# A graph network on one core: ids spread by TensorE, 2048-byte pieces of x and h, four output buffers in the first stage, and rows waited for by tile

## The chip, the cores and the metric

The kernel runs on one core of a Trainium2 chip. The metric is the device time of one execution in microseconds (us), lower is better. The kernel before took 2767.56 us, the median of three runs (2763.9 to 2769.71 us).

The engines have short names in the profile: PE is TensorE (PEld its weight loads), DVE is VectorE, ACT is ScalarE, POOL is GpSimd and SP is SyncE. A q behind a name means the engine's queue of instructions that are not counted as busy. SP issues the plain DMAs, POOL the indirect ones (gathers and scatters of rows by an index).

## What is computed

There are 50,000 nodes with 128 features each and 12,500 edges, sorted by their destination. Three layers of message passing with batch norm over all nodes are followed by a linear layer over the four node states, a layer norm, one graph convolution and a second layer norm:

```
h = x
for l in range(3):
    msg = relu(h[src] + edge_attr)
    agg = segment_sum(msg, dst, n)
    z = (1.0 + eps[l]) * h + agg
    u = z @ W1[l] + b1[l]
    u = gamma[l] * (u - u.mean(0)) * rsqrt(u.var(0) + 1e-5) + beta[l]
    h = relu(relu(u) @ W2[l] + b2[l])
y = concat(x, h1, h2, h3) @ lin_w + lin_b
x = layernorm(x + y)
h = x @ W.T
out = layernorm(x + segment_sum(h[src], dst, n) + h)
```

All values are float32. The destinations are the squares of evenly drawn numbers, so low node numbers have many edges and high ones few. For these inputs edge tile 95 ends at node 48,287, tile 96 at node 49,277 and tile 97 at node 49,988.

## The kernel before

**Tiling.** The nodes are cut into 98 groups of 512 (`GROUPS`; 128 partitions with 4 rows each), two groups making a pair of 1024 nodes (`PAIRS`, 49). The edges are cut into 98 tiles of 128 (`TILES`). Gathers of source rows come in chunks whose sizes stand in `SIZES` (seven tiles each, and 4, 2 and 1 at the end), destination rows in 14 chunks of `CT` = 7 tiles.

**Stage one of a layer** runs over steps s. In step s, PE multiplies group s of h (or x) with itself (`gram_sums`, for the variance of the batch norm), and tile t = s - `LEAD` of the messages with `eq` (`sum_tile`). `eq[:, t, :]` holds a 1 where two edges of tile t have the same destination, so the product gives each edge the sum of its destination. `inject` on DVE carries the running sum of a destination into the first edge of the next tile, which makes the tiles a chain. POOL gathers h[src] into `got` (`gather_src`, three buffers) and the destination rows of Z into `hd` (`gather_dst`). DVE adds the edge attributes (`add_edge_attr`), ACT applies the relu (`relu_msg`), ACT copies the tile's sums (`copy_total`), DVE adds them to `hd` (`add_total`). At the end POOL writes the changed rows into Z (`put_rows`), 98 scatters in order.

**Stage one of layer 0** does more in each step: DVE scales x to z (`scale_x`) and SP stores it (`store_z`); PE transposes x (`transpose_x`), ACT copies it (`copy_xT`), PE multiplies it with the first linear block (`linear_x`), DVE adds the bias (`add_y0`) and SP stores y0 (`store_y0`). Both kinds of store have two buffers, `z_new` and `row`; `scale_x(g)` waits for the store of z of group g - 2, `add_y0(g)` for the store of y0 of group g - 2. `eq` is made in this stage: SP copies the destination ids to all partitions (`broadcast_ids`, 14 DMAs of 448 KB), and DVE compares them tile by tile (`compare`, seven compares and three small copies for each chunk). The tables that order the later stages are computed on DVE in step 49 (`order_tables`).

**Stage two of a layer** goes over the groups: load z, transpose, W1, batch norm and relu (`relu_u` on ACT), W2, relu (`relu_h` on ACT), transpose back, and stores of h, of its transpose and of the next layer's z. SP loads the first pair of z when the scatters that touch it are done; for the first pair these are chunks 0, 1 and 2, which are 21 scatters. In the last layer the linear layer and the layer norm take the place of the stores of h. During stage two POOL gathers the destination rows of the next layer chunk by chunk; a chunk waits until the pair that holds its last destination is stored. Chunk 13 (tiles 91 to 97) therefore waits for the last pair, and POOL's source gathers of the next stage stand behind it.

**The final stage** goes over the groups and the edge tiles side by side, two tiles for each group from group 3 on (`final_steps`), and POOL first writes the out rows of the edges when the groups are stored (`put_out`).

**Order.** Each engine's instructions are written out in a fixed order and run in that order. Engines meet through semaphores. SP's DMAs are issued in order too, each after its own waits.

## Time and profile before

| | |
|---|---|
| median of three runs | 2767.56 us |
| the profiled execution | 2772.2 us, its span 2770.4 us |
| mean granted PE clock | 0.944 of full |
| busy: PE, PEld, DVE, ACT, POOL | 86%, 62%, 44%, 46%, 44% of the span |
| moved by DMA | 615.71 MB in 478,666 packets, mean 222 GB/s |

By the trace the program falls into these stretches: stage one of layer 0 until about 398 us, then 21 scatters until 428 us; stage two of layer 0 until 862 us; stage one of layer 1 and its scatters until 1046 us; stage two until 1479 us; stage one of layer 2 until 1655 us; stage two with the linear layer until 2333 us; the final stage until the end.

Busy shares are means over stretches with different limits, and each stretch is read for itself. A row of the chain of waits says what the end of the stretch was waiting for at that time; a row of idle time says how long an engine stood still and what let it go on.

### The profile page before, as it was taken

Reading aid. Unit: us, or ns where it says so; the run is one execution under the profiler, and the core shown is the slowest. Engines: PE = TensorE matmul, PEld = TensorE weight load, DVE = VectorE, ACT = ScalarE, POOL = GpSimd, SP = SyncE. Lnnn points to the kernel's source line nnn. Section 1 sums busy time; section 2 is a strip of 40 time slices with the busy share of each in tenths; the row PEclk is TensorE's granted clock in tenths of the full one; section 3 lists DMA queues with packets and bytes.
Section 4 is the critical chain, followed back from the end, with each engine's and each line's share of the span. In section 5 each row is a group of like instructions: output and inputs, shape, how many; then the busy total and the mean of one; then the engine's idle time right before and its main releaser. Section 6 shows DMA issues by size and latency. Waiting matters only on the chain.

```text
span 2770.4 us, 45549 instructions
## 1 busy us (share of the span) xinstructions
PE 2373.2 (86%) x13073; PEld 1720.5 (62%) x13073; DVE 1223.1 (44%) x4746; ACT 1277.7 (46%) x2483; POOL 1210.4 (44%) x1201
## 2 busy tenths in 40 slices
PE   4788887999997988999997989999999997666653
PEld 4787784555555984555555875666666665655553
DVE  3655562333332552333332552444444444566664
ACT  0222234666663335666662324444444443466674
POOL 6655527742123777741114777712111112567311
PEclk8989998999998988999999989999999998888998
DMA  7888966887777966887778966766666665444464
GB/s 229 266 270 253 284 202 200 294 280 250 259 255 240 266 179 222 292 273 257 250 260 244 266 171 210 241 206 212 203 201 212 197 208 166 124 130 144 132 205 133
DMA packets 478666, 615.71 MB, mean 222 GB/s; under 512 B 54619, under 2 KB 245134, under 8 KB 478422
## 3 DMA queue, kind: packets, MB, share of 16 engines
q1 hardware_dynamic: 440790, 540.70, 60.5%
q0 software_dynamic: 37632, 72.11, 9.1%
q8 instruction: 110, 1.80, 0.3%
q14 instruction: 134, 1.10, 0.1%
HBM read 335.13 MB, written 282.50 MB: 223 GB/s over the span
## 4 chain that ended last, share of the span: by engine, by line
PE 62%; DVE 9%; issue 9%; DMA 8%; POOL 4%; ACT 4%; SPq 3%; POOLq 0%; DVEq 0%; ACTq 0%
PE ps L953 17%; PE ps L947 16%; PE ps L972 7%; PE ps L877 5%; PE ps L939 4%; DMA y_rows<-row 3%; PE ps L961 3%; DMA z<-z_rows 3%; PE ps L915 3%; POOL z_rows L475 2%; PE ps L1018 2%; DVE ystat L776 2%; PE ps L1029 2%; ACT row L1146 1%; DVE ea L613 1%
## 5 line engine op out<-in xcount | busy, mean ns | idle before, releaser
L467 POOL DMA_INDIRECT hd<-z_rows,dst_i x294 | 293.4, 998 | 990.9 <-DMA z_rows<-z_new 908.9
L947 PE MATMUL ps<-zT,w 128*128 128x512 f32 x1176 | 558.6, 598 | 4.2 <-ACT zT L1077 4.2
L953 PE MATMUL ps<-vT,w 128*128 128x512 f32 x1176 | 553.3, 593 | 0.0
L1084 ACT ACTIVATE vT<-ps,bn_bias,bn_scale 128x512 f32<-128x512 f32 x588 | 457.1, 777 | 70.0 <-PE ps L947 46.3
L1099 ACT ACTIVATE hT<-ps,b_c 128x512 f32<-128x512 f32 x294 | 202.0, 687 | 619.5 <-PE ps L953 619.5
L684 DVE COPY row<-ps 128x512 f32<-128x512 f32 x196 | 135.6, 692 | 618.0 <-PE ps L961 618.0
L947 PEld LDWEIGHTS ps<-zT,w 128*128 128x128 f32 x1176 | 224.5, 191 | 286.3 <-issue 279.2
L877 PE MATMUL ps<-xg 128*128 128x129 f32 (+1 forms) x2352 | 327.8, 287 | 27.9 <-DMA xg<-h_rows 27.9
L475 POOL DMA_INDIRECT z_rows<-hd,put_i x294 | 287.8, 979 | 106.4 <-issue 98.8
L877 PEld LDWEIGHTS ps<-xg 128*128 128x128 f32 (+1 forms) x2352 | 304.2, 203 | 28.8 <-DMA xg<-h_rows 28.8
L953 PEld LDWEIGHTS ps<-vT,w 128*128 128x128 f32 x1176 | 200.8, 191 | 140.5 <-issue 140.5
L939 PEld LDWEIGHTS ps<-ident,z 128*128 128x128 f32 x1176 | 145.7, 143 | 208.1 <-issue 124.7
L450 POOL DMA_INDIRECT got<-h_rows,src_i x196 | 224.4, 1145 | 59.7 <-issue 58.5
L939 PE MATMUL ps<-ident,z 128*128 128x128 f32 x1176 | 180.8, 277 | 43.7 <-DMA z<-z_rows 43.2
L1071 ACT ACTIVATE tot<-ps,rep_c 128x128 f32<-128x128 f32 x294 | 108.3, 369 | 177.3 <-DVE ea L626 165.3
L895 PE MATMUL ps<-lin,zT 128*128 128x128 f32 x784 | 117.3, 296 | 84.9 <-DVE row L604 84.6
L626 DVE SCALAR_TENSOR_TENSOR ea<-ps,cont,ea 1x128 f32<-1x128 f32 x291 | 98.6, 339 | 206.5 <-PE ps L915 162.8
L1077 ACT COPY zT<-ps 128x512 f32<-128x512 f32 x294 | 169.2, 575 | 42.0 <-PE ps L939 41.6
L1055 ACT COPY zT<-ps 128x512 f32<-128x512 f32 x98 | 57.1, 583 | 266.3 <-PE ps L886 266.3
L691 DVE RECIPROCAL ystd<-ystd 128x4 f32<-128x4 f32 x98 | 17.4, 178 | 351.9 <-ACT ystd L1103 351.9
L1010 PE MATMUL ps<-ident,z 128*128 128x128 f32 x392 | 65.5, 293 | 125.1 <-ACT vT L1139 114.9
L450 POOL DMA_INDIRECT got<-in_x,src_i x98 | 107.1, 1092 | 129.6 <-DVE ea L613 103.4
(139 smaller groups left out, 3986.6 us busy)
## 6 DMA issues: line engine op xcount, KB each, us to landing
z_rows<-z_new SPq DMA_DIRECT2D x392, 256.0 KB
z<-z_rows SPq DMA_DIRECT2D x392, 256.0 KB
h_cols<-hT SPq DMA_DIRECT2D x196, 256.0 KB, 2.7
h_rows<-row SPq DMA_DIRECT2D x196, 256.0 KB
xg<-h_rows SPq DMA_DIRECT2D x196, 256.0 KB
y_rows<-row SPq DMA_DIRECT2D x98, 256.0 KB
got<-h_cols SPq DMA_DIRECT2D x98, 256.0 KB, 2.7
ea<-h_cols SPq DMA_DIRECT2D x98, 256.0 KB, 3.2
```

The costliest lines, as they stand in the source:

```text
L450: pool.indirect_dma_start(got[k][:, u, :], None, rows, bass.IndirectOffsetOnAxis(src_i[:, t:t + 1], 0), bounds_check=rows.shape[0] - 1, oo ...
L467: pool.indirect_dma_start(hd[:, t, :], None, rows, bass.IndirectOffsetOnAxis(dst_i[:, t:t + 1], 0), bounds_check=rows.shape[0] - 1, oob_is ...
L475: pool.indirect_dma_start(Z_flat, bass.IndirectOffsetOnAxis(put_i[:, t:t + 1], 0), hd[:, t, :], None, bounds_check=NODES - 1, oob_is_err=F ...
L684: dve.tensor_copy(row[k][:, :, :], psR[:, :].rearrange("p (r d) -> p r d", d=D)).then_inc(row_up, 1)
L877: last = pe.matmul(psG[:, 0:D + 1], xg[q][0:parts, r, 0:D], xg[q][0:parts, r, 0:D + 1], start=g == 0 and r == 0, stop=g == GROUPS - 1 and ...
L939: last = pe.transpose(psZ[:, r * P:(r + 1) * P], z[q][:, r * D:(r + 1) * D], ident[:, :])
L947: pe.matmul((psU0, psU1)[c][:, :], w1[:, c * D:(c + 1) * D], zT[n % 2][:, :], start=True, stop=True).then_inc(u_up, 1)
L953: last = pe.matmul(psH[:, :], w2[:, c, :], vT[n % 2][:, c, :], start=c == 0, stop=c == 1)
L972: last = pe.matmul(psL[g % 2][:, r * D:(r + 1) * D], cols[:, r * P:(r + 1) * P], lin[:, y, :], start=y == 1, stop=y == LAYERS)
L1077: act.copy(zT[n % 2][:, :], psZ[:, :]).then_inc(zT_up, 1)
L1084: act.activation(vT[n % 2][:, c, :], (psU0, psU1)[c][:, :], ACT.Relu, bias=bn_bias[:, c:c + 1], scale=bn_scale[:, c:c + 1]).then_inc(v_up, 1)
L1099: act.activation(hT[n % 2][:, :], psH[:, :], ACT.Relu, bias=b2_c[:, :]).then_inc(hT_up, 1)
```

## The change

- **Ids.** `broadcast_ids` and its 14 DMAs are gone. PE spreads the ids of four tiles at a time with four transposes of a column that is read 128 times (`spread_ids`, one call in each of the first 25 steps), and DVE compares four tiles in one instruction that reads the result from PSUM.
- **x and h in 2048-byte pieces.** The buffers `xg` had 132 floats for each row, with a 1 behind the 128 features, so that the products with themselves gave the sums too. They now have 128, a load is one piece of 2048 bytes for each partition instead of four of 512, and the sums come from ACT (`accum_out` on `copy_xT` and `relu_h`) and one reduction on DVE (`sum_h`).
- **Four output buffers in stage one of layer 0** for each of z and y0: `z_new` and the two halves of `vT[0]`, `row` and `hT`. The stores have semaphores of their own, and what uses these buffers next waits for them.
- **Rows of the last two dst chunks waited for by tile**: each of the tiles 84 to 97 waits for the pair of its own last destination.
- **First src chunks of 2 and 5 tiles** instead of one of 7, and `LEAD` is 6 instead of 10.

```diff
-LEAD = 10
+LEAD = 6
-SIZES = [7] * 13 + [4, 2, 1]
+SIZES = [2, 5] + [7] * 12 + [4, 2, 1]
...
-        xg = bufs("xg", [P, R, D + 4], XS)
+        xg = bufs("xg", [P, R, D], XS)
...
+        y0_out = row + [t[:, :].rearrange("p (r d) -> p r d", d=D) for t in hT]
+        z0_out = z_new + [vT[0][:, c, :].rearrange("p (r d) -> p r d", d=D) for c in range(2)]
...
                 for t in range(c * CT, (c + 1) * CT):
+                    by_tile = c >= CHUNKS - 2
+                    if l and (by_tile or t == c * CT):
+                        last = t if by_tile else (c + 1) * CT - 1
+                        need = pool.value_load(reach[0:1, last:last + 1], min_val=16, max_val=16 * PAIRS)
+                        for kk in range(2):
+                            pool.wait_ge(z_stored[kk], need + 16 * PAIRS * (l - 1))
...
                 for c in range(NSC):
                     gather_src(l, c)
-                    if l == 0 and c + 1 < CHUNKS:
-                        gather_dst(0, c + 1)
+                    if l == 0 and 1 <= c < CHUNKS:
+                        gather_dst(0, c)
...
-            def compare(c):
-                lo = c * CT
-                dve.wait_ge(bc_in[c % 4], 16 * (c // 4 + 1))
-                for t in range(lo, lo + CT):
-                    last = dve.tensor_scalar(eq[:, t, :], flat[:, t * P:(t + 1) * P], dst_c[:, t:t + 1], None, ALU.is_equal)
+            def compare(j):
+                lo, hi = 4 * j, min(4 * j + 4, TILES)
+                dve.wait_ge(ids_spread, j + 1)
+                mine = dst_c[:, lo:hi].unsqueeze(2).to_broadcast([P, hi - lo, P])
+                dve.tensor_tensor(eq[:, lo:hi, :], psR[:, 0:(hi - lo) * P].rearrange("p (t e) -> p t e", e=P), mine, ALU.is_equal).then_inc(eq_up, 1)
...
             def scale_x(g):
-                k = g % 2
+                k = g % OS
                 dve.wait_ge(x_in[g % XS], 16 * (g // XS + 1))
-                dve.wait_ge(z_stored[k], 16 * (g // 2))
+                dve.wait_ge(z0_stored[k], 16 * (g // OS))
...
+            def spread_ids(j):
+                pe.wait_ge(lin_up, 1)
+                pe.wait_ge(eq_up, j)
+                for t in range(4 * j, min(4 * j + 4, TILES)):
+                    last = pe.transpose(psR[:, (t % 4) * P:(t % 4 + 1) * P], dst_s[:, t:t + 1].to_broadcast([P, P]), ident[:, :])
+                last.then_inc(ids_spread, 1)
...
-                act.copy(zT[g % 2][:, :], psX[:, :]).then_inc(xT_up, 1)
+                if g < GROUPS - 1:
+                    act.activation(zT[g % 2][:, :], psX[:, :], ACT.Copy, accum_out=h_sums[:, g:g + 1]).then_inc(xT_up, 1)
```

SP's queue at the start of the program, behind the loads of the ids, before:

```order
L275 DMA xg<-in_x 128x4x128
L246 DMA eq<-in_dst 128x896
...
L275 DMA xg<-in_x 128x4x128 x2
L251 DMA w<-in_L_gnn_W 128x256
L252 DMA w<-in_L_gnn_W 128x2x128
...
L257 DMA b_c<-in_L_gnn_b 128x1
L286 DMA ea<-in_edge_attr 128x7x128 x3
...
L292 DMA z_rows<-z_new 128x512
```

and now:

```order
L272 DMA xg<-in_x 128x512 x5
L248 DMA w<-in_L_gnn_W 128x256
L249 DMA w<-in_L_gnn_W 128x2x128
...
L254 DMA b_c<-in_L_gnn_b 128x1
L283 DMA ea<-in_edge_attr 128x2x128
L283 DMA ea<-in_edge_attr 128x5x128
L283 DMA ea<-in_edge_attr 128x7x128
...
L289 DMA z_rows<-z_new 128x512
```

The broadcasts of ids (`eq<-in_dst`, four of them ahead of the first store of z) are gone, each load of x is a plain block of 128 x 512, and the first three loads of edge attributes carry 14 tiles instead of 21.

PE in the first steps of stage one of layer 0, about the first tile (`ps<-ea,eq` is `sum_tile`, `ps<-xg` `gram_sums`, `ps<-lin,zT` `linear_x`), before:

```order
L886 MATMUL ps<-ident,xg 128x128 x4
L877 MATMUL ps<-xg 128x129 x4
L895 MATMUL ps<-lin,zT 128x128 x4
L915 MATMUL ps<-ea,eq 128x128
L886 MATMUL ps<-ident,xg 128x128 x4
```

and now:

```order
L896 MATMUL ps<-ident,dst_s 128x128 x4
L904 MATMUL ps<-ident,xg 128x128 x4
L888 MATMUL ps<-xg 128x128 x4
L913 MATMUL ps<-lin,zT 128x128 x4
L933 MATMUL ps<-ea,eq 128x128
L896 MATMUL ps<-ident,dst_s 128x128 x4
```

Four transposes of ids stand in each of the first 25 steps, between the tile and the transposes of x, and the products with themselves are one column narrower.

POOL where stage two of layer 0 ends and stage one of layer 1 begins, before:

```order
L458 TENSOR_LOAD reach
L458 ISA x2
L460 REGISTER_ALU
L467 DMA hd<-z_rows,dst_i 128x128 x7
L450 DMA got<-h_rows,src_i 128x128 x98
L475 DMA z_rows<-hd,put_i 50176x128 x98
```

and now:

```order
L467 DMA hd<-z_rows,dst_i 128x128
L463 TENSOR_LOAD reach
L463 ISA x2
L467 DMA hd<-z_rows,dst_i 128x128
L446 DMA got<-h_rows,src_i 128x128 x98
L475 DMA z_rows<-hd,put_i 50176x128 x98
```

Where one load of `reach` and one wait stood ahead of seven gathers, each of the last fourteen gathers has its own.

## Rows read from the trace of the kernel before

**Rows 1.** The page's head: span, busy shares, DMA packets.

```profile
span 2770.4 us, 45549 instructions
DMA packets 478666, 615.71 MB, mean 222 GB/s; under 512 B 54619, under 2 KB 245134, under 8 KB 478422
```

**Rows 2.** Idle time by releaser, 0 to 430 us: engine line, waited for, us, times, longest.

```profile
PE ps L895 <- DVE row L604: 84.6, 48, 13.6
DVE row L604 <- DMA y_rows<-row: 59.2, 34, 4.4
```

**Rows 3.** The chain of waits, layer 0's stage one: start us, us, what.

```profile
26.62 1.77 SPq L246
28.44 0.55 SPq L275
29.03 7.32 DMA z_rows<-z_new
```

**Rows 4.** DVE in order of time, from 30 us: start us, us, instructions [idle before].

```profile
36.45 0.49 DVE L598 TENSOR_SCALAR z_new<-xg,self_w 128x512 f32<-128x512 f32 x1 [13.39 <-DMA z_rows<-z_new]
47.24 0.54 DVE L598 TENSOR_SCALAR z_new<-xg,self_w 128x512 f32<-128x512 f32 x1
231.29 4.07 DVE L578 SCALAR_TENSOR_TENSOR put_need_f<-pair_end_f,first_id,put_need_f 1x49 f32<-1x49 f32 x14
```

**Rows 5.** Line 598 (`scale_x`): duration min/median/max, first and last start.

```profile
L598 DVE TENSOR_SCALAR z_new<-xg,self_w x98: 467/470/690, 17.7 to 394.2; 128x512 f32<-128x512 f32 x98
```

**Rows 6.** By stretch, all engines: us, PE, PEld, DVE, ACT, POOL busy, PEclk, DMA share, GB/s.

```profile
30.00:398.00 368.00, 286.81 (x2248) 277.86 (x2249) 214.00 (x619) 91.74 (x196) 196.86 (x185) 0.91 0.85 268
300.00:340.00 40.00, 31.12 (x265) 30.15 (x266) 23.26 (x60) 11.27 (x24) 22.68 (x23) 1.00 0.94 297
430.00:860.00 430.00, 425.36 (x1566) 230.67 (x1567) 130.97 (x194) 266.32 (x392) 163.21 (x166) 0.99 0.77 261
900.00:980.00 80.00, 74.29 (x651) 72.95 (x650) 47.12 (x170) 26.47 (x61) 63.23 (x56) 1.00 0.98 266
```

**Rows 7.** By stretch, line 604 alone (`add_y0`, one a step): us, DVE, PEclk, share, GB/s.

```profile
320.00:340.00 20.00, 4.10 (x6) 1.00 0.95 298
360.00:380.00 20.00, 4.72 (x7) 1.00 0.82 271
```

**Rows 8.** The chain of waits, one step of layer 0's stage one.

```profile
387.44 0.44 PE ps L886 x4
...
390.13 0.44 PE ps L886 x4
```

**Rows 9.** POOL in order of time, layer 1's stage one.

```profile
865.38 0.99 POOL L467 DMA_INDIRECT hd<-z_rows,dst_i  x1 [38.39 <-DMA z_rows<-z_new]
874.49 0.99 POOL L450 DMA_INDIRECT got<-h_rows,src_i  x1 [0.31 <-issue]
...
1016.90 1.06 POOL L475 DMA_INDIRECT z_rows<-hd,put_i  x1 [0.30 <-issue]
```

**Rows 10.** The chain of waits where layer 1's stage two begins.

```profile
1043.17 2.24 DMA z_rows<-hd,put_i
1046.22 2.71 DMA z<-z_rows
```

**Rows 11.** Line 458 (the load of `reach`): duration min/median/max.

```profile
L458 POOLq TENSOR_LOAD <-reach x42: 284/529/1167, 513.6 to 2278.4; - x42
```

**Rows 12.** PE in order of time, start of the final stage.

```profile
2350.35 0.63 PE L1010 MATMUL ps<-ident,z 128*128 128x128 f32 x4 [1.56 <-ACT vT L1139]
2356.45 0.80 PE L915 MATMUL ps<-got,eq 128*128 128x128 f32 x2 [5.47 <-DMA got<-z_rows,src_i]
```

**Rows 13.** Costliest groups of ACT in stage two: busy, mean ns of one.

```profile
L1084 ACT ACTIVATE vT<-ps,bn_bias,bn_scale 128x512 f32<-128x512 f32 x588 | 457.1, 777 | 70.0 <-PE ps L947 46.3
L1099 ACT ACTIVATE hT<-ps,b_c 128x512 f32<-128x512 f32 x294 | 202.0, 687 | 619.5 <-PE ps L953 619.5
L1077 ACT COPY zT<-ps 128x512 f32<-128x512 f32 x294 | 169.2, 575 | 42.0 <-PE ps L939 41.6
```

More of the change, by code:

```diff
@@ L431, in _ @@
                                      pattern=[[-1, P]], channel_multiplier=1))
-            for q in range(XS):
-                after(pool.memset(xg[q][:, :, D:D + 1], 1.0))
             for q in range(TS):
@@ L876, in gram_sums @@
                 for r in range(R):
-                    last = pe.matmul(psG[:, 0:D + 1], xg[q][0:parts, r, 0:D], xg[q][0:parts, r, 0:D + 1],
-                                     start=g == 0 and r == 0, stop=g == GROUPS - 1 and r == R - 1)
+                    first, final = g == 0 and r == 0, g == GROUPS - 1 and r == R - 1
+                    rows = h_in[q][0:parts, r * D:(r + 1) * D]
+                    last = pe.matmul(psG[:, 0:D], rows, rows, start=first, stop=final)
                 last.then_inc(gram_mm, 1)
+            def spread_ids(j):
[4 more added lines that the diff above has]
+                last.then_inc(ids_spread, 1)
             def transpose_x(g):
@@ L980, in _ @@
                         sum_tile(l, t, ea)
+                    if l == 0 and s < FOURS:
+                        spread_ids(s)
                     if l == 0 and s < GROUPS:
```

155 lines of the change are left out of this document (85 added, 70 removed).

## The prediction

> **What bounds the kernel now.** I read the page first, then the chain of waits to find the stretches, then each stretch by its busy time, its waits and its timeline.
>
> The span is 2770.4 us [rows 1]. The stages two of layers 0 and 1 belong to PE: from 430 to 860 us it is busy for 425.36 of 430.00 us, with DMA at a share of 0.77 [rows 6]. The change touches only ACT's `relu_h` there. What it touches lies in stage one of layer 0 and in the seams between the stages.
>
> In stage one of layer 0 PE stands still. It waited 84.6 us for `row` before line 895, and DVE itself waited 59.2 us for stores of y0 [rows 2]. A step needs 2.69 us of PE where nothing holds it (from the transposes at 387.44 to those at 390.13, [rows 8]). The 98 calls of `scale_x` run from 17.7 to 394.2 us [rows 5], which is 3.8 us a step. Two output buffers let a step start only when the store of two steps back has landed, and that took 7.32 us for the first [rows 3]. DMA is the next limit: 297 GB/s at a share of 0.94 between 300 and 340 us [rows 6], with six calls of `add_y0` in 20 us, 3.3 us a step [rows 7].
>
> At the start of stage one in layers 1 and 2 and of the final stage, POOL decides. In layer 1 it begins the last seven destination gathers at 865.38, when the last z is stored, the source gathers at 874.49, and the scatters at 1016.90 [rows 9]; the last of the 21 scatters that stage two needs is issued at 1043.17, and z is loaded at 1046.22 [rows 10]. Between 874.49 and 1016.90 lie 98 gathers, 1.45 us each, and the rows show no wait but for the issue [rows 9], so what is taken off in front comes off the end.
>
> **The change part by part.** Sums are made against the profiled execution, 2772.2 us, with its span of 2770.4; it lies 4.6 us above the median of the three runs, and I take these 4.6 us off at the end.
>
> *Start of layer 0.* SP reached the first store of z at 29.03. Of what stood ahead of it four broadcasts go; the last took SP 1.77 us [rows 3], and the other three are alike at some 0.6 us each by the chain's one load of x at 0.55 [rows 3], so about 3.6 us: the store is issued at 25.4 and lands 7.3 us later, at 32.7. Before, step 2 waited for this landing (36.45, [rows 4]); with four buffers step 4 does, which began at 47.24 [rows 4]. So step 4 begins at 32.7, 14.5 us earlier. Less may be queued ahead (broadcasts and 7 tiles of attributes go), which I leave in the range.
>
> *The other 93 steps of layer 0.* Bytes of a step: x, z and y0 at 256 KB, and attributes, source and destination rows at 64 KB each, 0.983 MB in all. At 297 GB/s these are 3.31 us, as counted above, and at a full share 3.11 us. The loads of x change from 512 to 2048 bytes a piece. Where nearly all pieces have 512 bytes (layer 1, 900 to 980 us), 266 GB/s fill a share of 0.98, a rate of 271; where they have 2048 (430 to 860 us), 261 GB/s fill 0.77, a rate of 339 [rows 6]. For 0.262 MB that is 0.967 against 0.773 us, 0.19 us less: 2.92 us a step, and 3.11 at the share of 0.94. PE needs 2.69 us, so DMA sets the pace: 93 x 3.11 = 289 us. PE transposes four tiles of ids in 21 of these steps, each 0.44 us (the price of four transposes of x, [rows 8]): 3.13 us of PE, about DMA's pace, and I add 4 us for steps in which both are late. DVE's compare of 128 x 512 out of PSUM costs what `add_y0` does, 4.10/6 = 0.68 us [rows 7], and DVE's old compares go; its 214 busy us of 368 [rows 6] hide it, and without cover it would be 25 x 0.68 = 17 us. The tables still hold DVE for 4.07 us [rows 4], no longer a small thing when DMA has no slack: 3 us. So step 97 scales x at 32.7 + 289 + 4 + 3 = 329 instead of 394.2: **65 us**. The last scatters hang on that step's store, so this comes through whole.
>
> The ends for this term: if the bytes keep the mean rate of the whole stretch, 268 GB/s [rows 6], a step is 3.67 us and the term 394 - (32.7 + 341 + 4) = 16 us; if DMA never binds, the pace is that of 360 to 380 us, 2.86 us [rows 7], and the term 394 - (32.7 + 266 + 9) = 86 us, 9 being the ids' transposes in full.
>
> A rule that speaks against the pieces: by the Trainium skill, "DMA: Bandwidth & Descriptors" (Specifications), a transfer reaches line rate from 512 bytes on. The two shares above speak against it here. By that rule the 0.19 us a step would not come, and the time would be 2704 us instead of 2685 (the second rival below).
>
> *Waits by tile.* Only tiles 96 and 97 end in the last pair, so two gathers instead of seven stand behind the last store. Seven gathers took 874.49 - 865.38 = 9.11 us [rows 9], 1.30 each: 6.5 us off, in layer 1 and again in layer 2. Between 96 and 97 POOL loads a value, 529 ns by the median [rows 11], with two more instructions: 0.7 us on. Net 5.8 x 2 = **11.6 us**. Tile 95 ends in pair 47, stored two groups earlier, time enough for one gather.
>
> *First chunks of 2 and 5, LEAD 6.* In layers 1 and 2 POOL issues the same 98 gathers, so splitting the first chunk moves PE's first tile and not the scatters: 0. Six products instead of ten stand ahead of the first tile; the four others fall among later tiles, whose chain ends before the scatters. If that cover is gone it costs 4 x 0.9 us a layer.
>
> *Final stage.* PE waited 5.47 us for the first chunk at 2356.45 [rows 12]. Five destination and five source gathers less stand ahead of its first tile, 13 us, so the wait goes: **5.5 us**; the groups' own chain is late next.
>
> *ACT's sums and `sum_h`.* The trace has no ACT instruction with an accumulator. In stage two a group costs ACT 2 x 0.777 + 0.687 + 0.575 = 2.82 us [rows 13] of 430/98 = 4.39. From below nothing can be gained, since PE is busy. From above it costs nothing until it adds more than 1.57 us a group. I take 0, by the plain `relu_h` row. The narrower products and `sum_h` are below 1 us.
>
> Sum: 65 + 11.6 + 5.5 = 82 us. 2772.2 - 82 = 2690, less 4.6: **2685 us**.
>
> **The rivals.**
>
> *PE sets the pace.* DMA ran above 297 GB/s at times and a step is paced by PE and its chain at 2.86 us: the term is 86, the sum 103, the time 2664. For it speaks that the share falls to 0.82 at 360 to 380 us with seven steps in 20 us [rows 7]; against it that POOL's gathers had ended by then.
>
> *The pieces bring nothing.* 3.31 us a step: 93 x 3.31 = 308, the term 394 - (32.7 + 308 + 7) = 46, the sum 63, the time 2704. It is also what comes if the four buffers only lengthen the queues. For it speaks that 0.94 was reached with stores still waiting; against it the two rates of [rows 6].
>
> *DMA keeps its mean rate.* At 268 GB/s the term is 16, the sum 33, the time 2735. Then the waits for y0 were a sign of full queues and not of too few buffers. Against it stand 40 us at 297 GB/s with the same mix.
>
> *The gathers are hidden.* If stage one of layers 1 and 2 and the final stage end by another chain, 17 of the 82 us stay: 2702. The unbroken row of POOL instructions speaks against it. In this way the waits by tile would not do what they say.
>
> *Slower: ACT's accumulator.* If it lengthens `relu_h` by more than 1.57 us, ACT becomes the bound of the 196 groups of layers 0 and 1. It outweighs the 82 us from 1.57 + 82/196 = 1.99 us on; at 2.3 us it costs 0.73 x 196 = 143 us, for 2685 + 143 = 2828. An operation of 0.687 us would have to take 3 us.
>
> **How the numbers follow.** The forecast (2673 to 2697) has 0.49, PE's pace 0.17, pieces that bring nothing 0.15, the mean rate 0.10, hidden gathers 0.05, the slower case 0.03, and 0.01 is left. The range holds the first three, the hidden gathers and part of the mean rate's upper flank: 2655 to 2724, with some 0.15 outside. Faster by over 0.2% (about what a measurement of this kernel can tell from no change) has 0.96, within it 0.01, slower 0.03.
>
> **What would show it.** The last `scale_x` at about 329 us, with DMA near 0.94 and over 300 GB/s between 100 and 300 us; at 308 us it is PE's pace, above 345 us the pieces or the stores. DVE's waits for stores of y0 nearly gone. DMA packets down by three for each 2048 bytes of x and h, 3 x 98 x 384 = 112,900, and some thousands for the ids: about 364,000. Two gathers instead of seven between the last store of a layer and its first source gather, and scatters of layer 1 beginning 142 us after the source gathers as before. No wait of 5 us of PE at the first tile of the final stage. `relu_h` under 1 us. It is wrong if step 4 still waits for a store past 36 us, or if the end of layer 1's stage one hangs on DVE or PE instead of POOL.

## The result, and the profile after

The changed kernel took 2677.59 us, the median of four runs (2673.74 to 2689.34), against 2765.73 us for the kernel before, measured again beside it (2761.65 to 2769.71). The ratio is 0.9689, with a 95% interval of 0.9653 to 0.9724: 3.1% faster. The forecast was 2685 us, with a range of 2655 to 2724.

The profiled execution of the changed kernel took 2673.7 us, with a span of 2671.9; before it was 2770.4 [rows 1], so 98.5 us of span went. The medians are only 88.1 us apart: the profiled execution of the kernel before lies 6.5 us above its median, that of the changed kernel 3.9 below. So some 10 of the 98.5 us belong to the two executions that are compared and not to the change, and no second trace of the kernel before shows in which stretches they lie. The head of the page:

```profile
span 2671.9 us, 46108 instructions
...
DMA packets 363939, 609.36 MB, mean 228 GB/s; under 512 B 54443, under 2 KB 94606, under 8 KB 363690
```

The packets fell to 363,939, as counted ahead. Of idle time by releaser between 0 and 430 us (columns: engine line, waited for, us, times, longest), these rows answer to [rows 2]:

```profile
PE ps L913 <- DVE row L602: 10.2, 7, 4.2
...
PE ps L913 <- DVE hT L602: 5.4, 6, 1.3
...
DVE ea L611 <- DMA got<-in_x,src_i: 5.9, 4, 3.0
```

PE's 84.6 us of waiting for the bias add are now 15.6 (`row` and `hT` are the four buffers of y0), and DVE no longer waits for a store of y0 at all. The third row is new.

`scale_x` by line, to be held against [rows 5] (the two rows share one line because two of the four buffers lie in `vT`):

```profile
L596 DVE TENSOR_SCALAR z_new<-xg,self_w x50: 467/468/673, 17.7 to 317.0; 128x512 f32<-128x512 f32 x50
L596 DVE TENSOR_SCALAR vT<-xg,self_w x48: 464/468/478, 24.5 to 311.2; 128x512 f32<-128x512 f32 x48
```

The last call starts at 317.0 instead of 394.2 us: 77.2 us, where 65 were forecast. Step 4, the fifth call, starts at 29.8 and waits for nothing:

```profile
29.82 0.48 DVE L596 TENSOR_SCALAR z_new<-xg,self_w 128x512 f32<-128x512 f32 x1
```

All engines by stretch (us, then PE, PEld, DVE, ACT, POOL busy, granted clock, DMA share, GB/s):

```profile
30.00:320.00 290.00, 267.92 (x2323) 265.14 (x2322) 197.97 (x520) 101.53 (x297) 211.35 (x185) 0.98 0.93 315
220.00:260.00 40.00, 38.05 (x338) 37.73 (x336) 26.99 (x73) 14.92 (x45) 31.47 (x29) 1.00 1.02 355
```

PE is busy for 38.05 of 40 us; in [rows 6] it was 31.12 of 40. The timeline shows where the other 2 us are. First one step inside a chunk of edge attributes, PE and ACT's copy (start us, us, engine line):

```profile
224.05 0.60 PE L904 MATMUL ps<-ident,xg 128*128 128x128 f32 x4
...
224.48 1.06 PE L888 MATMUL ps<-xg 128*128 128x128 f32 x8
...
224.68 0.60 ACT L1076 ACTIVATE zT<-ps 128x512 f32<-128x512 f32 x1 [1.75 <-PE ps L904]
...
225.18 0.20 ACT L1076 ACTIVATION_READ_ACCUMULATOR zT<-ps 128x1 f32 x1
...
225.38 1.08 PE L913 MATMUL ps<-lin,zT 128*128 128x128 f32 x8
...
226.30 0.39 PE L938 MATMUL ps<-mix,tot 128*128 128x129 f32 x2
...
226.52 0.39 PE L933 MATMUL ps<-ea,eq 128*128 128x128 f32 x2
...
226.74 0.60 PE L904 MATMUL ps<-ident,xg 128*128 128x128 f32 x4
```

From 224.05 to 226.74 is a step of 2.69 us without a hole on PE, the same 2.69 as in [rows 8], where it was reached only when nothing held PE. Now it is the rule. The exception comes once in seven tiles. `add_edge_attr` (DVE L611) starts every 20.05 us:

```profile
231.36 1.07 DVE L611 TENSOR_TENSOR ea<-ea,got 128x896 f32<-128x896 f32 x1
...
251.42 1.07 DVE L611 TENSOR_TENSOR ea<-ea,got 128x896 f32<-128x896 f32 x1
```

Seven steps of 2.696 would be 18.87 us, so each chunk costs 1.18 us more: this add takes 1.07 us of DVE, the relu on ACT 0.95 us behind it, and the carry into the next tile, the copy and the bias add come late by that. PE then waits about 1 us.

The seam between layers on POOL, against [rows 9] (start us, us, instruction, idle before):

```profile
783.36 1.00 POOL L467 DMA_INDIRECT hd<-z_rows,dst_i  x1 [7.19 <-DMA z_rows<-z_new]
788.42 0.99 POOL L467 DMA_INDIRECT hd<-z_rows,dst_i  x1 [4.06 <-DMA z_rows<-z_new]
789.72 1.00 POOL L467 DMA_INDIRECT hd<-z_rows,dst_i  x1 [0.30 <-issue]
791.02 1.00 POOL L446 DMA_INDIRECT got<-h_rows,src_i  x1 [0.30 <-issue]
...
933.28 1.06 POOL L475 DMA_INDIRECT z_rows<-hd,put_i  x1 [0.31 <-DVE hd L635]
```

Two gathers, not seven, stand between the last store and the first source gather. From that one (791.02) to the first scatter (933.28) it is 142.3 us, as it was before (142.4). In the final stage PE's first tile no longer waits, where it waited 5.47 us [rows 12]:

```profile
2262.23 0.63 PE L1030 MATMUL ps<-ident,z 128*128 128x128 f32 x4 [1.81 <-ACT vT L1176]
2262.70 0.39 PE L933 MATMUL ps<-got,eq 128*128 128x128 f32 x2
```

ACT's relu of stage two costs what it did [rows 13]:

```profile
L1132 ACT ACTIVATE hT<-ps,b_c 128x512 f32<-128x512 f32 x194 | 133.3, 687 | 259.1 <-PE ps L971 259.1
```

**Where the 98.5 us went.** Between marks of the two timelines: first scatter of layer 0 at 398.4 and 320.5, 77.9 us; from there to the first source gather of layer 1 476.1 and 470.5, 5.6 us; layer 1's gathers to scatters 142.4 and 142.3, 0.1; its scatters to the next source gather 475.5 and 469.4, 6.1; layer 2's gathers to scatters 141.7 and 143.2, -1.5; from layer 2's first scatter to the end 1136.3 and 1126.0, 10.3. The sum is 98.5.

So the seams came as priced (11.7 against 11.6), and by these two traces layer 0 brought 13 us more than priced and the end 5 more; of these 18 us some 10 may be the difference of the two executions named above. The first question is what sets the pace of layer 0 now. The chain of waits of the changed kernel, cut to 0 to 300 us, names one engine above all:

```profile
by line: POOL got L446 34.3%; POOL hd L467 34.2%; issue 20.8%; DMA id_rows<-in_dst 2.0%; DMA hd<-in_x,dst_i 1.3%; SPq L233 1.0%; POOLq L446 0.9%; POOLq L467 0.9%; PE ps L913 0.7%; PE ps L888 0.5%; PE ps L874 0.4%; DVE ea L611 0.3%; ACT ea L
```

Three theories can be had from the same trace: PE, busy 38.05 of 40 us; POOL, on the chain and without a gap but its issues of 0.30 us; the transfers, at a share of 1.02.

### The profile page after: what moved, and what is told of

It reads as the page before. It is cut to its first block, busy times and chain, and to the rows that moved or that the text cites. A ratio compares the mean times of both kernels' runs of the same rounds, so it can differ in the third digit from the quotient of the medians.

```text
span 2671.9 us, 46108 instructions
## 1 busy us (share of the span) xinstructions
PE 2338.9 (88%) x13171; PEld 1695.2 (63%) x13171; DVE 1206.2 (45%) x4638; ACT 1304.2 (49%) x2783; POOL 1226.7 (46%) x1194
## 2 busy tenths in 40 slices
DMA packets 363939, 609.36 MB, mean 228 GB/s; under 512 B 54443, under 2 KB 94606, under 8 KB 363690
## 4 chain that ended last, share of the span: by engine, by line
PE 64%; POOL 9%; issue 8%; DVE 7%; DMA 5%; ACT 5%; SPq 2%; POOLq 0%; DVEq 0%; ACTq 0%
PE ps L971 18%; PE ps L965 17%; PE ps L990 8%; PE ps L957 5%; PE ps L888 4%; POOL got L446 4%; POOL hd L467 4%; DMA z<-z_rows 3%; PE ps L979 3%; PE ps L933 2%; PE ps L1038 2%; DVE ystat L785 2%; ACT row L1183 2%; PE ps L1049 2%; POOL z_rows L475 1%
## 5 line engine op out<-in xcount | busy, mean ns | idle before, releaser
L888 PE MATMUL ps<-xg 128*128 128x128 f32 (+1 forms) x2352 | 318.6, 280 | 21.0 <-DMA xg<-h_rows 21.0
L888 PEld LDWEIGHTS ps<-xg 128*128 128x128 f32 (+1 forms) x2352 | 294.4, 197 | 21.9 <-DMA xg<-h_rows 21.9
L1103 ACT COPY zT<-ps 128x512 f32<-128x512 f32 x294 | 169.4, 576 | 49.6 <-PE ps L957 49.1
L513 POOL DMA_INDIRECT out_rows<-hd,put_i x98 | 95.8, 978 | 156.0 <-DMA out_rows<-row 126.1
L990 PE MATMUL ps<-lin,got 128*128 128x128 f32 x784 | 151.8, 275 | 1.6 <-ACT hT L1130 1.6
```

Of the source, the lines that this page charges most:

```text
L888: last = pe.matmul(psG[:, 0:D], rows, rows, start=first, stop=final)
L990: last = pe.matmul(psL[g % 2][:, r * D:(r + 1) * D], cols[:, r * P:(r + 1) * P], lin[:, y, :], start=y == 1, stop=y == LAYERS)
L1103: act.copy(zT[n % 2][:, :], psZ[:, :]).then_inc(zT_up, 1)
```

## The experiments

Each is the changed kernel with one edit, unless it says otherwise. All numbers beside a median are read from the trace of that kernel's profiled execution: the start of the last `scale_x` of layer 0; the seams, from the first scatter of a layer to the next layer's first source gather; stage one of layers 1 and 2 together, from the first source gather to the first scatter; and the end, from layer 2's first scatter. The runs were made in three groups on two chips: the kernel before took 2762.56 us beside the first four, 2772.68 beside the four whose names start with x, and 2768.05 beside the last four. So medians of different groups are compared by their ratios, and a few us between them say nothing.

```
kernel     median   ratio to before [95%]     last     seam   seam   stage one  end
                                              scale_x  0-1    1-2    of 1 and 2
before     2765.73  1                         394.2    476.1  475.5  284.1      1136.3
changed    2677.59  0.9689 [0.9653, 0.9724]   317.0    470.5  469.4  285.5      1126.0
u_buf      2706.99  0.9795 [0.9775, 0.9816]   346.3    470.2  472.1  286.1      1126.8
u_512      2680.64  0.9702 [0.9683, 0.9721]   318.8    472.9  470.2  285.8      1125.7
u_bcast    2678.76  0.9699 [0.9678, 0.9719]   317.7    470.6  468.7  285.7      1129.9
only_buf   2701.84  0.9780 [0.9760, 0.9800]   319.0    476.3  475.6  286.2      1136.3
x_spdst    2673.45  0.9641 [0.9625, 0.9657]   314.2    468.4  469.9  283.9      1128.6
x_gram     2673.78  0.9636 [0.9619, 0.9653]   314.3    470.7  469.6  286.9      1127.6
x_early    2666.99  0.9623 [0.9596, 0.9649]   309.5    470.1  472.4  277.8      1132.6
x_both     2662.22  0.9596 [0.9578, 0.9612]   311.2    470.4  470.5  279.7      1127.9
u_tile     2693.08  0.9739 [0.9706, 0.9772]   317.7    475.8  475.8  287.6      1125.3
u_chunk    2668.99  0.9658 [0.9620, 0.9695]   305.4    470.3  470.1  288.1      1130.2
two_512    2713.94  0.9803 [0.9770, 0.9836]   351.4    472.0  469.8  287.9      1129.7
two_bcast  2732.74  0.9872 [0.9838, 0.9907]   379.2    470.8  469.6  284.4      1125.0
```

The columns repeat where nothing was edited, which shows how far they can be trusted: the seams with waits by tile lie within 468.4 and 472.9; stage one of layers 1 and 2, for the kernels in which it is as changed, within 283.9 and 287.9; and the end, for the kernels with the changed waits and chunks, within 1125.0 and 1129.9 but for x_early's 1132.6.

### Each part taken back

**u_buf**: two buffers.

```diff
-OS = 4
+OS = 2
```

> The changed kernel with two output buffers in stage one, as before, instead of four; all else stays. By the theory that TensorE sets the pace of layer 0's stage one (2.70 us a step while no edge attribute is spread, 3.10 while one is, with the transfers close behind), the store of y that frees a buffer becomes the last wait again: most of the stage's gain of 77 us goes, the last scatter_x ends 40 to 65 us later than 317 us, VectorE waits for the y store again, and the time is about 2730 us (2715 to 2745). By the theory that the 2048-byte pieces made the gain and the buffers only let it through, the steps stay near 3.0 us and the time is under 2700.

Measured: 2706.99 us, the last `scale_x` at 346.3, so 29.3 us later and not 40 to 65. DVE's wait for the stores of y0 is back (0 to 430 us):

```profile
DVE row L602 <- DMA y_rows<-row: 29.9, 27, 3.7
```

It is the mechanism expected, at half of its price: with 29.9 us of waits instead of the 59.2 of [rows 2], two buffers cost less in the changed kernel than they did before. So something else in the change shortened these waits (two_512 and two_bcast, below).

**u_512**: pieces of 512 bytes.

```diff
-        xg = bufs("xg", [P, R, D], XS)
+        xg = bufs("xg", [P, R, D + 4], XS)
...
-                    sp.dma_start(h_in[q], H[l][g]).then_inc(x_in[q], 16)
+                    sp.dma_start(xg[q][:, :, 0:D], H[l][g].rearrange("p (r d) -> p r d", r=R)).then_inc(x_in[q], 16)
```

> The changed kernel with x and h loaded in 512-byte pieces again (the buffers' rows padded, as before), the rest as changed. By the theory that TensorE sets the pace of layer 0's stage one, the DMA share goes to 1.00 there and the transfers, by the rates 271 and 339 GB/s used before, need 0.19 us a step more: where they had no room left (share .98 to 1.00 from 140 us on) they set the pace now, so the last scale_x is 8 to 18 us later than 317 us, and the time 2685 to 2697 us. By the theory that the transfers set the pace in the changed kernel already, the whole 18 us and more. By the theory that pieces of 512 bytes cost nothing (the page DMA: Bandwidth and Descriptors), no change: 2678 us within 3.

Measured: 2680.64 us, the last `scale_x` 1.8 us later. The 18 us did not come. The stretch 220 to 260 us:

```profile
220.00:260.00 40.00, 38.05 (x337) 37.73 (x337) 27.12 (x72) 15.04 (x44) 31.46 (x29) 1.00 1.04 345
```

It moves 345 GB/s with pieces of 512 bytes, 27% above the 271 that the prediction allowed them at a full share, and PE is as busy as with large pieces. The transfers don't set the pace in either kernel.

**u_bcast**: ids by the 14 broadcast DMAs (the expectation says 24), with the old compares.

```diff
-                    if l == 0 and s < FOURS:
-                        spread_ids(s)
...
-                    if l == 0 and s < FOURS:
-                        compare(s)
+                    if l == 0 and 1 <= s < 1 + CHUNKS:
+                        compare(s - 1)
...
+                    if l == 0 and 3 <= s + 3 < CHUNKS:
+                        broadcast_ids(s + 3)
```

> The changed kernel with the ids again brought to all partitions by broadcast DMAs and compared as before, instead of spread by TensorE's transposes. By my theory the start of layer 0's stage one is late again (step 4 at 45 to 48 us instead of 29.8), and 24 broadcasts take the DMA engines beside x: the last scale_x is 14 to 22 us later, the time 2692 to 2702 us. If the spreading on TensorE costs the pace as much as it saves at the start (0.4 us more a step over the steps that carry it would be lost and won alike), the time is within 5 us of the changed kernel's 2678.

Measured: 2678.76 us, the last `scale_x` 0.7 us later. Step 4 starts at 32.01 us and not at 45, after a wait for the first store of z:

```profile
32.01 0.68 DVE L620 TENSOR_SCALAR z_new<-xg,self_w 128x512 f32<-128x512 f32 x1 [4.39 <-DMA z_rows<-z_new]
```

The early start is thus the buffers' and not the ids': with four buffers step 4 stands at 32.0 with broadcasts and at 29.8 without. After it the broadcasts' kernel falls back (154 matmuls between 30 and 60 us against 211) and makes up for it later, since its steps carry no transposes of ids, and since its third add of edge attributes finds its source rows there, where that of the changed kernel waits 3.04 us for them (u_chunk, below).

**only_buf**: the kernel before with four buffers and nothing else of the change but the sums on ACT (u_512, u_bcast, u_tile and u_chunk together).

> The kernel before with four output buffers in stage one alone (and the changed kernel's sums on ScalarE, which belong to neither); ids by broadcast DMAs, 512-byte pieces, waits by parts and the old chunks. By the theory that the buffers take away the wait that set the pace and the next bound, transfers or TensorE, is 0.5 to 0.7 us a step lower, this alone gives 45 to 55 of the 88 us: about 2715 us (2705 to 2730). By the theory that the DMA engines were the bound in before already and only fewer descriptors help, it gives under 15 us: 2750 to 2766.

Measured: 2701.84 us, 61 us below the kernel before where 45 to 55 were expected, and the last `scale_x` at 319.0: 75.2 us earlier with the buffers alone. (The two traces differ by 73.5 us of span, 13 more than the medians, for the reason given with the result.)

```profile
30.00:320.00 290.00, 259.96 (x2207) 255.69 (x2208) 203.19 (x591) 99.19 (x288) 207.43 (x185) 0.97 1.01 336
220.00:260.00 40.00, 38.05 (x335) 37.59 (x334) 27.12 (x72) 15.08 (x44) 31.60 (x28) 1.00 1.03 337
```

With the broadcasts and 512-byte pieces it moves 336 GB/s for 290 us on end, and PE has the same 38.05 of 40 us.

### What sets the pace of layer 0

**x_spdst**: the destination rows of layer 0 leave POOL's queue. SP loads plain tiles of x in their place, so layer 0 works on rows that are not those of the index: the same bytes, without the gathers.

```diff
+                    if l == 0 and s < TILES:
+                        if s % CT == 0:
+                            sp.wait_ge(dst0_in[s // CT % 2], 16 * CT * (s // CT // 2))
+                        sp.dma_start(hd[:, s, :], x[s * P:(s + 1) * P, :]).then_inc(dst0_in[s // CT % 2], 16)
...
-                    if l == 0 and 1 <= c < CHUNKS:
-                        gather_dst(0, c)
```

> The changed kernel, but in layer 0's stage one the 98 loads of destination rows leave POOL's queue: SP loads as many bytes as plain tiles of x in order, so the destination index is left out in layer 0. POOL's queue then carries 98 gathers there instead of 196. By the theory that TensorE sets the pace (38.05 of 40 us busy with 338 matmuls, 2.70 us a step), nothing moves: last scale_x at 317 us within 3, time 2678 within 5. By the theory which the chain of waits of the changed kernel suggests, that POOL's gathers set the pace (two of them each step, no idle time between), the steps fall to what TensorE allows and below 2.70 us, the last scale_x comes 15 us or more earlier and the time is about 2660 us.

Measured: 2673.45 us, the last `scale_x` at 314.2, 2.8 us earlier.

```profile
100.00:140.00 40.00, 38.05 (x337) 37.73 (x337) 27.27 (x72) 14.92 (x45) 15.91 (x14) 1.00 0.98 330
```

POOL is busy for 15.91 us instead of 31.34, and PE still does 337 matmuls in 40 us. The 68% of the chain that POOL held were worth next to nothing here. The 2.8 us fit the start: between 30 and 60 us PE does 243 matmuls against the changed kernel's 211, and no add of edge attributes waits for source rows there, since fewer gathers stand ahead of them. With half of its gathers gone, POOL waits for the adds that free its buffers (60 to 300 us), and the step stays as it was:

```profile
POOL got L450 <- DVE ea L612: 138.5, 11, 18.3
```

A chain followed back to an engine with no idle time stays on that engine, whether it sets the pace or not.

**x_gram**: less work for PE. The products with themselves take three of a partition's four rows in layer 0, so its sums of squares lack a quarter of the nodes.

```diff
-                for r in range(R):
+                used = R if l else R - 1
+                for r in range(used):
```

> The changed kernel, but in layer 0's stage one TensorE forms the products of h's rows with themselves for three of each partition's four rows (the fourth is left out of the sums of squares). That takes some 0.22 us of TensorE's work from each of 98 steps. By the theory that TensorE sets the pace, the steps fall from 2.70 to 2.48 us as far as the transfers allow: 15 to 22 us less, last scale_x at 295 to 302 us, time 2656 to 2663; and if the transfers stand close behind (345 to 355 GB/s at share 1.0), 5 to 10 us less. By the theories that POOL's gathers or the transfers set it, 2678 us within 3.

Measured: 2673.78 us, the last `scale_x` at 314.3: 2.7 us, by none of the theories' numbers but nearest to nothing. The timeline tells why:

```profile
224.03 0.60 PE L905 MATMUL ps<-ident,xg 128*128 128x128 f32 x4
...
224.46 0.83 PE L889 MATMUL ps<-xg 128*128 128x128 f32 x6
...
224.66 0.60 ACT L1077 ACTIVATE zT<-ps 128x512 f32<-128x512 f32 x1 [1.75 <-PE ps L905]
...
225.31 1.13 PE L914 MATMUL ps<-lin,zT 128*128 128x128 f32 x8
...
226.72 0.60 PE L905 MATMUL ps<-ident,xg 128*128 128x128 f32 x4
```

The step is 2.69 us still. PE runs the transposes of x (L905), the products (L889) and then the linear block (L914), which needs ACT's copy of those very transposes. The copy starts 0.63 us after the transposes and ends 0.60 later, at 225.26, and PE stands still until then (its weight loads waited 28.0 us in 67 places between 60 and 300 us, against 16.0 in 11 in the changed kernel). In the changed kernel eight products filled just this time. So two limits lie at the same height: PE's 24 matmuls of 0.112 us, and the round trip over ACT in PE's fixed order. "PE sets the pace" holds for its order, not only for its amount of work. That the round trip is what kept the step at 2.69 us is read from this timeline; no run shortens it.

**x_early**: the adds of edge attributes and their relu one step ahead, on DVE and ACT alike.

```diff
-                    if -2 <= t < TILES - 2 and t + 2 == STARTS[CHUNK_OF[t + 2]]:
-                        add_edge_attr(l, CHUNK_OF[t + 2])
+                    if -3 <= t < TILES - 3 and t + 3 == STARTS[CHUNK_OF[t + 3]]:
+                        add_edge_attr(l, CHUNK_OF[t + 3])
```

> The changed kernel with the edge attributes of a chunk added, and its messages' relu taken, one step (tile) earlier on VectorE and ScalarE. In the changed kernel TensorE waits 0.97 us at each chunk's first step in stage one of layer 0, and less surely in the other layers. By the theory that TensorE sets layer 0's pace, these waits go: 14 chunks by 1.0 us, so 12 to 15 us less in layer 0, last scale_x at 303 us, time about 2664; more if stage one of layers 1 and 2 has the same bound. By the theory that POOL or the transfers set it, the wait at TensorE moves elsewhere and the time is 2678 within 3.

Measured: 2666.99 us. The stop at each chunk is gone:

```profile
220.00:260.00 40.00, 39.90 (x355) 39.73 (x355) 28.08 (x76) 15.38 (x45) 31.46 (x29) 1.00 1.03 361
```

355 matmuls in 40 us against 338, with POOL and DMA unchanged in work: this is the run that shows PE, with what its queue waits for, as the pace, since neither of the other two was relieved. The last `scale_x` is 7.5 us earlier, not 12 to 15. The rest went mostly at the start, where the source rows come later than the earlier add wants them; DVE waits 10.4 us for them, 5.9 in the changed kernel. The longest two:

```profile
32.81 0.43 DVE L611 TENSOR_TENSOR ea<-ea,got 128x256 f32<-128x256 f32 x1 [5.80 <-DMA got<-in_x,src_i]
...
58.23 1.09 DVE L611 TENSOR_TENSOR ea<-ea,got 128x896 f32<-128x896 f32 x1 [3.29 <-DMA got<-in_x,src_i]
```

Stage one of layers 1 and 2 fell from 285.5 to 277.8 us together, which the prediction held to be POOL's own. It still is: in layer 1 POOL's 98 source gathers follow each other with no gap but the issue of 0.30 us in both kernels, and their own durations add up to 108.8 us instead of 112.4, which is the whole difference of 138.7 to 142.3.

**x_both**: x_early, and the tables' counts, one a step. (The expectation says 16 counts; the trace has 14, steps 50 to 63.)

```diff
-                for c in range(CHUNKS):
+            def count_chunk(c):
...
+                    if l == 0 and 0 <= s - TILES // 2 - 1 < CHUNKS:
+                        count_chunk(s - TILES // 2 - 1)
+                    if l == 0 and s == TILES // 2 + 1 + CHUNKS:
+                        finish_tables()
```

> x_early's edit, and the order tables' 16 counts on VectorE spread over the steps 50 to 65, one a step, instead of one piece of 4.1 us. In the changed kernel TensorE waited 4.2 us for VectorE at that piece, and its clock then stood at 0.50 in the 5 us from 180 us on. By the theory that the whole of it is lost time where TensorE sets the pace, about 7 us less than x_early: 2657 us. By the prediction's price of the tables, 3 us less than x_early; by the theory that another resource sets the pace, nothing.

Measured: 2662.22 us, ratio 0.9596, the fastest kernel here and clear of the changed kernel's interval; against x_early the intervals overlap. In the changed kernel the tables had stopped PE and then lowered its clock:

```profile
174.32 4.11 DVE L579 SCALAR_TENSOR_TENSOR put_need_f<-pair_end_f,first_id,put_need_f 1x49 f32<-1x49 f32 x14
...
179.82 2.05 PE L913 MATMUL ps<-lin,zT 128*128 128x128 f32 x8 [4.24 <-DVE row L602]
```

```profile
175.00:180.00 5.00, 0.76 (x7) 0.60 (x6) 4.54 (x17) 0.78 (x3) 3.78 (x5) 0.87 0.92 316
180.00:185.00 5.00, 5.00 (x24) 5.00 (x25) 2.32 (x7) 0.94 (x3) 4.09 (x4) 0.50 0.60 182
```

Spread out, this goes: between 140 and 220 us x_both does 693 matmuls, x_early 655, which at 0.112 us is 4.3 us. But its last `scale_x` is 1.7 us later than x_early's. The time was given back where DVE waited for source rows, 14.9 us in all, longest here:

```profile
59.30 1.09 DVE L614 TENSOR_TENSOR ea<-ea,got 128x896 f32<-128x896 f32 x1 [5.58 <-DMA got<-in_x,src_i]
...
284.57 1.09 DVE L614 TENSOR_TENSOR ea<-ea,got 128x896 f32<-128x896 f32 x1 [3.01 <-DMA got<-in_x,src_i]
```

Once the time is won on PE, the source rows are the next thing to be late. POOL is close behind PE: between 140 and 220 us it issues 56 gathers in x_both as in the changed kernel, rows for 28 steps, while PE's 693 matmuls are 28.9 steps of 24 (in the changed kernel 609, 25.4 steps). That this is why the rows at 284.57 are late fits, but no run separates it. A price for the tables in time isn't shown by this pair.

### Seams, chunks, and which part made the 77 us

**u_tile**: waits by part again.

```diff
-                    by_tile = c >= CHUNKS - 2
+                    by_tile = False
```

> The changed kernel with the destination gathers of the last two chunks waiting for a whole part again, as in the kernel before, instead of tile by tile. By the theory of the prediction the seam between the layers (last product of stage two to the first source gather) is 5.8 us longer in each of the two seams and in the one ahead of the final stage if that wait is on the path: 2684 to 2696 us, likeliest 2690. If the first chunks and the lead of 6 carry these seams, under 3 us.

Measured: 2693.08 us; the two seams are 5.3 and 6.4 us longer, priced at 5.8 each. The end is not longer (1125.3 against 1126.0). POOL at the seam, seven gathers behind the last store:

```profile
787.79 0.99 POOL L467 DMA_INDIRECT hd<-z_rows,dst_i  x1 [37.28 <-DMA z_rows<-z_new]
...
796.88 1.00 POOL L446 DMA_INDIRECT got<-h_rows,src_i  x1 [0.30 <-issue]
```

**u_chunk**: the old chunks, lead and order of the destination gathers.

```diff
-LEAD = 6
+LEAD = 10
...
-SIZES = [2, 5] + [7] * 12 + [4, 2, 1]
+SIZES = [7] * 13 + [4, 2, 1]
...
-                    if l == 0 and 1 <= c < CHUNKS:
-                        gather_dst(0, c)
+                    if l == 0 and c + 1 < CHUNKS:
+                        gather_dst(0, c + 1)
```

> The changed kernel with the chunks [7]*13+[4,2,1], a lead of 10 and the old order of the destination gathers, as in the kernel before; waits by tile, four buffers, the pieces and the ids stay. By the prediction the first chunks bring nothing in stage one and 5.5 us in the final stage: 2683 us, and the stretch from the first source gather to the first scatter of layers 1 and 2 stays at 142 us. By the theory that the short first chunk also lets the first tiles of each layer start sooner after a seam, 8 to 15 us: 2686 to 2693 us. only_buf, which undoes pieces, ids, waits and chunks together, is 23 us above the changed kernel, and its stage one of layer 0 ends only 2 us later: so u_tile and u_chunk together should carry about 20 us, more than the sum of 17 priced.

Measured: 2668.99 us, lower than the changed kernel by the median and not apart from it by the intervals. But its trace is another one. Layer 0's last `scale_x` is at 305.4, 11.6 us *earlier*: this part of the change costs time in layer 0. What waits, by the changed kernel's timeline:

```profile
31.05 0.42 DVE L611 TENSOR_TENSOR ea<-ea,got 128x256 f32<-128x256 f32 x1 [0.75 <-DMA got<-in_x,src_i]
...
38.57 0.82 DVE L611 TENSOR_TENSOR ea<-ea,got 128x640 f32<-128x640 f32 x1 [1.91 <-DMA got<-in_x,src_i]
...
57.18 1.09 DVE L611 TENSOR_TENSOR ea<-ea,got 128x896 f32<-128x896 f32 x1 [3.04 <-DMA got<-in_x,src_i]
```

and PE between 30 and 60 us, u_chunk's row, where the changed kernel has 24.04 us and 211 matmuls:

```profile
30.00:60.00 30.00, 29.79 (x269) 29.63 (x269) 20.96 (x44) 9.27 (x28) 23.52 (x22) 1.00 1.01 361
```

With ten steps of lead the source rows are there when they are added; with six, DVE waits for them in the first 60 us, and everything behind it on DVE waits too. These waits are 5.7 us, and the 58 matmuls that PE is behind by 60 us are 6.5 us; the rest of the 11.6 is not placed. Against it stand 2.6 us more in stage one of layers 1 and 2 and 4.2 us more at the end, both hardly beyond the scatter of their columns. The sum over the stretches is -4.4 us. That u_tile and u_chunk together should carry 20 us was wrong for layer 0, and close only for the end.

**two_512** and **two_bcast**: u_buf's edit with u_512's, and with u_bcast's.

> Two output buffers and 512-byte pieces, ids by TensorE as changed. With four buffers the pieces moved the last scale_x by 1.8 us (317.0 and 318.8), with two buffers the changed kernel stands at 346 us, 48 below the kernel before. By the theory that with two buffers the landing of y's store is the last wait, and that 512-byte pieces on x lengthen it, most of these 48 us is the pieces': last scale_x at 370 to 390, time 2730 to 2750. By the theory that the broadcasts of the ids and their 30 us at the start were what the 48 us are, the last scale_x stays within 5 us of 346 and the time within 5 of 2707.

Measured: 2713.94 us, the last `scale_x` at 351.4, 5.1 us after u_buf's.

> Two output buffers and ids by broadcast DMAs with the old compares, 2048-byte pieces as changed. The counterpart of two_512: by the theory that the pieces carry the 48 us, the last scale_x is at 350 to 362 us (the late start alone, part of it made up) and the time 2710 to 2725; by the theory that the broadcasts carry them, at 375 to 394 us and 2735 to 2755.

Measured: 2732.74 us, the last `scale_x` at 379.2, 32.9 us after u_buf's. DVE waited for stores of y0 for 47.4 us in 0 to 430 us (37.4 in two_512, 29.9 in u_buf, 59.2 before):

```profile
DVE row L626 <- DMA y_rows<-row: 47.4, 29, 4.1
```

So with two buffers the ids carry 33 us and the pieces 5; the broadcasts' theory holds in both runs, its bounds missed by 0.4 us of place and 2 us of time. With four buffers the same two parts are worth 0.7 and 1.8 us, each alone. And with the old chunks, both together are worth 13.6 (only_buf's 319.0 against u_chunk's 305.4).

## Why the prediction came out as it did

The time came 7 us below the forecast, inside its own range of 2673 to 2697. The steps did not all hold, and for the largest term the number was luck: its reason was wrong, and a cost that the prediction put at nothing made up for part of it. Without the cut of lead and first chunks the stage would have ended at 305.4 (u_chunk), 24 us ahead of the 329 forecast and almost where the rival "PE sets the pace" had it.

**Start of layer 0: nearly.** Step 4 was forecast for 32.7 us, waiting for the first store to land, and came at 29.8 without a wait. The mechanism (it waits in place of step 2) is what u_bcast shows, at 32.0.

**"DMA sets the pace": wrong.** PE's order sets it, with the stop at each chunk. The stretch was read with a limit that isn't one: 297 GB/s at a share of 0.94 was made into 316 at a full share, and the changed kernel moves 355, x_early 361. The mean step over the 93 steps is (317.0 - 29.8)/93 = 3.09 us, against 3.11 forecast before the 7 us for ids and tables. That the two agree is chance. What is in the 3.09: 2.69 of PE's step, which is 251 us; about 1.2 at each of a dozen chunks; 0.4 in each of the 21 steps that spread ids; nearly 7 for the tables; and about 10 for source rows that are late at the start, by u_chunk (DVE's own waits for them are 5.9). These come to some 290 us where 287 were measured, so they overlap a little. The rival "PE sets the pace" had the right mechanism and asked for 308 us; with the late source rows of the first 60 us away (u_chunk) it is 305. It had a chance of 0.17, and its own objection (that POOL's gathers had ended in the stretch it was read from) carried little: x_spdst took half of them away, and 2.8 us came.

**The pieces' 0.19 us a step: wrong.** It was 18 us in the sum and brought 1.8. The two rates 271 and 339 GB/s were GB/s divided by share, from stretches with other mixes, and that division does not give the rate at a full share: u_512 reaches 345 with small pieces. The rival "the pieces bring nothing" was right on the pieces and wrong on the time (2704), since it still had DMA as the pace. By the Trainium skill, "DMA: Bandwidth & Descriptors" (Specifications), a transfer is at line rate from 512 bytes on. u_512's 345 GB/s, against 355 with large pieces, agrees with that within 3%, against the prediction's reading.

**Tables, 3 us: too small.** PE waited 4.24 us and then ran 5 us at a granted clock of 0.50, the lower of its two levels (1.2 GHz): 24 matmuls where the neighbouring 5 us have 45 to 47, so 2.5 us more. Together nearly 7 of PE's time. Spread out, 4.3 us of matmuls came back between 140 and 220 us (x_both against x_early), and none of it reached the end of the stage.

**Waits by tile: held.** 11.7 us against 11.6, and u_tile gives 5.3 and 6.4 back.

**First chunks and lead at 0: wrong for layer 0.** They cost 11.6 us there. The prediction looked at layers 1 and 2 and never asked when the first source rows arrive in layer 0 while four steps of lead are cut. In layers 1 and 2 the 0 is not contradicted: the 2.6 us of u_chunk lie within the scatter, and the kernel before, with the old chunks, stands at 284.1 against 285.5.

**Final stage, 5.5 us: the wait went, the size was off.** The end became 10.3 us shorter. Which edit does it: only_buf and u_tile both lack the waits by tile, and with the new chunks the end is 11.0 us shorter; u_chunk has the waits by tile with the old chunks, and is 6.1 us shorter than before. PE's wait at its first tile is there in both kernels that lack both parts (5.5 us before, 5.8 in only_buf) and gone in u_tile and in u_chunk alike. So either takes it away alone; what the end gained beyond the wait stays open, beside a scatter of this column of up to 7.6 us.

**ACT's sums at 0: held.** The relu keeps its 687 ns. The accumulator costs an instruction of its own (0.19 to 0.20 us, above), which in stage one of layer 0 lies behind the copy that PE waits for; PE goes on when the copy ends and not when the sum is read (225.26 and 225.31 in x_gram).

**The unbroken row of gathers as the bound of stage one in layers 1 and 2: held, but its length is not fixed.** It was 142.3 us as forecast, and no gap opens in it in x_early either. But x_early, which doesn't touch the gathers, shortens their durations, and the two layers come to 277.8 from 285.5 us.

**What stays open.** Why x_early shortens these rows of gathers (in layer 1 a gather beside DVE's add of a full chunk reads 2.04 us in the changed kernel, and mostly 1.0 to 1.9 in x_early, which fits a gather held up beside the add, but no run separates the two). Where the 10 us lie by which the two profiled executions differ more than the medians. How much of the 11.6 us of u_chunk is the lead, the sizes or the order of the destination gathers. And the kernel that suggests itself was not tried: old chunks and lead in layer 0, x_both's edits, and everything else as changed.

## What to carry to other kernels

When one wait is taken from a step, ask for the next limit in every engine's own order, with the round trips in it, and not in the GB/s: the step that PE had run when nothing held it (2.69 us, in the rows before the change) was the pace of the changed kernel, and edits that help the same wait do not add up: the buffers alone gave 75.2 us of the stage, ids and pieces beside them 13.6 more (only_buf against u_chunk), though with two buffers the ids alone are worth 33. An engine without idle time on the chain of waits is no bound until it is relieved and the time falls. A cut of the prefetch distance has to be priced where the prefetch is youngest, in the first steps of the program.

## What the runs showed of the hardware

- A DMA share near 1 is no ceiling, and GB/s divided by it no rate at a full share. At shares from 1.02 to 1.04 the same stage moved 337, 345, 355 and 361 GB/s (only_buf, u_512, changed, x_early), and it did so with pieces of 512 bytes too.
- After PE had been idle for 4.24 us at 175 to 180 us, its granted clock was 0.50 in the next 5 us and 0.95 in the 5 after that. The wait of 4.2 us cost PE nearly 7.
- A gather on POOL that is beside DVE's add of 128 x 896 reads about twice as long in the profile; that the add is the cause is not isolated. In the changed kernel, at the add of 231.36 us shown above:

```profile
229.92 1.00 POOL L446 DMA_INDIRECT got<-in_x,src_i  x1 [0.31 <-issue]
...
231.22 2.09 POOL L446 DMA_INDIRECT got<-in_x,src_i  x1 [0.30 <-issue]
```
